# A Mamba layer's second-half convolution, divided between VectorE and GpSimd

## The edit

VectorE takes over blocks 0 to 2 of the second half with its fused operation: blocks 0 and 1 after the diagonal matrices and ahead of its copy of B and C, block 2 ahead of its first input term. GpSimd keeps block 3. The semaphore conv_done still counts four blocks.

```diff
-                def conv(m):
-                    dve.wait_ge(S["xs_copied"], m + 1)
-                    um = U[:, m, 0:HALF].rearrange("p (b t) -> p b t", b=2)
+                def conv(m, n=0):
+                    dve.wait_ge(S["xs_copied"], NBLK * n + m + 1)
+                    um = U[:, m, n * HALF:(n + 1) * HALF].rearrange("p (b t) -> p b t", b=2)
                     for k in range(DCONV - 1):
-                        tap = dve.scalar_tensor_tensor(out=um, in0=XS[0][:, m, :, k:k + L], scalar=conv_w[:, m, k:k + 1],
+                        tap = dve.scalar_tensor_tensor(out=um, in0=XS[n][:, m, :, k:k + L], scalar=conv_w[:, m, k:k + 1],
                                                        in1=um, op0=ALU.mult, op1=ALU.add)
...
-                            tap.then_inc(S["half_done"], 1)
+                            tap.then_inc(S["half_done" if n == 0 else "conv_done"], 1)
...
                 g.then_inc(S["diag_ready"], 1)
+                dve.wait_ge(S["const_ready"], 2)
+                conv(0, 1)
+                conv(1, 1)
                 dve.wait_ge(S["dbl_ps"], 2)
...
+                conv(2, 1)
                 input_term(0)
...
                 pool.wait_ge(S["const_ready"], 2)
-                for m in range(NBLK):
-                    pool.wait_ge(S["xs_copied"], NBLK + m + 1)
...
+                m = NBLK - 1
+                pool.wait_ge(S["xs_copied"], NBLK + m + 1)
+                um = U[:, m, HALF:].rearrange("p (b t) -> p b t", b=2)
+                part = HC[:, 0, 0:HALF].rearrange("p (b t) -> p b t", b=2)
+                for k in range(DCONV - 1):
+                    step(pool.tensor_scalar(part, XS[1][:, m, :, k:k + L], conv_w[:, m, k:k + 1], None, ALU.mult))
+                    tap = pool.tensor_tensor(um, um, part, ALU.add)
+                    if k < DCONV - 2:
+                        step(tap)
+                    else:
+                        tap.then_inc(S["conv_done"], 1)
                 pool.wait_ge(S["conv_done"], NBLK)
```

## What the kernel has to compute

```python
xz = x @ W_in.T;  xs, z = split(xz, 2)            # 512 channels each
u  = silu(sum(conv_w[:, k] * shift(xs, 3 - k) for k in range(4)) + conv_b)
dt, Bm, Cm = split(u @ W_x.T, [128, 144])
dt = softplus(dt @ W_dt.T + b_dt)
h[t] = exp(dt[t] * A) * h[t - 1] + dt[t] * Bm[t] * u[t]
y[t] = (h[t] * Cm[t]).sum(states) + D * u[t]
out  = (y * silu(z)) @ W_out.T
```

## The kernel as it stood

| what | before |
| --- | --- |
| median of 3 runs | 1194.17 us (1192.51 to 1195.98) |
| the profiled execution | 1193.77 us, span 1191.8 us |
| busy: PE, DVE, ACT, POOL | 86%, 62%, 53%, 44% |
| GpSimd's convolution, first start to last end | 19.36 to 57.32 us |
| ScalarE's copies of the last two blocks end (xs_copied 7 and 8) | 32.58 and 33.73 us |
| granted TensorE clock, 34 to 42 us | 1.00 |
| granted TensorE clock, 48 to 57.4 us | 0.52 |
| granted TensorE clock, 60 to 68 us and 76 to 86 us | 0.57 and 0.50 |
| granted TensorE clock, 94 to 102 us | 1.00 |
| VectorE busy, 68 to 76 us and 76 to 86 us | 7.61 and 9.21 us |

### One profiled run, no edit

One profiled execution on the slowest core, in us unless ns is written; L12 is line 12 of the kernel. 1 busy time (PEld: TensorE's weight loads), 2 busy tenths in 40 slices (PEclk: granted clock), 3 DMA queues, 4 the chain that ended last, 5 costly groups with the idle time before them and its releaser, 6 DMA issues.

```text
span 1191.8 us, 14636 instructions
## 1 busy us (share of the span) xinstructions
PE 1019.7 (86%) x4522; PEld 668.5 (56%) x4522; DVE 744.1 (62%) x1708; ACT 626.7 (53%) x1595; POOL 525.1 (44%) x726
## 2 busy tenths in 40 slices
PE   7789877876878899898899989988998899998880
PEld 2446555765444347553466746665666556664770
DVE  3689789894787113797477547655766566535334
ACT  6778779980545311435667356735675456510341
POOL 3988788890153831123424262325332433015342
PEclk9859888998887999998999989999999999998895
DMA  3133322231980000100000000000000000003983
GB/s 112 38 133 90 99 86 63 91 116 40 358 246 1 1 1 1 33 1 1 1 1 1 1 1 0 2 1 1 1 1 1 0 1 1 1 1 137 301 252 106
DMA packets 36764, 69.10 MB, mean 58 GB/s; under 512 B 3848, under 2 KB 21260, under 8 KB 35920
## 3 DMA queue, kind: packets, MB, share of 16 engines
q1 hardware_dynamic: 33856, 63.43, 16.8%
q0 software_dynamic: 2256, 4.21, 1.0%
q10 hardware_dynamic: 576, 0.52, 0.1%
HBM read 58.69 MB, written 17.72 MB: 64 GB/s over the span
## 4 chain that ended last, share of the span: by engine, by line
PE 44%; DVE 23%; ACT 7%; issue 7%; POOL 5%; DMA 2%; SPq 0%; ACTq 0%; POOLq 0%; DVEq 0%
PE psum L1030 6%; PE psum L1054 5%; PE psum L956 5%; PE psum L782 5%; PE psum L922 4%; DVE arena L1960 4%; DVE arena L1971 3%; PE psum L1043 3%; POOL arena L2279 3%; PE psum L1125 2%; ACT arena L1346 2%; PE psum L790 2%; DVE arena L1798 2%; DVE arena L1939 2%; DVE arena L1933 2%
## 5 line engine op out<-in xcount | busy, mean ns | idle before, releaser
L2279 POOL TENSOR_TENSOR arena<-arena 128x1024 f32<-128x1024 f32 x64 | 155.1, 2445 | 31.4 <-PE psum L615 18.5
L2323 POOL TENSOR_TENSOR arena<-arena 128x512 f32<-128x512 f32 x48 | 52.8, 1100 | 250.9 <-DVE arena L1939 250.6
L1960 DVE TENSOR_REDUCE arena<-psum 128x1 f32<-128x512 f32 x128 | 87.9, 687 | 63.5 <-PE psum L1030 63.4
L1054 PE MATMUL psum<-arena 128*128 128x256 f32 x512 | 122.2, 380 | 5.6 <-ACT arena L1536 5.6
L1030 PE MATMUL psum<-arena 128*128 128x512 f32 x256 | 125.3, 616 | 0.0
L1054 PEld LDWEIGHTS psum<-arena 128*128 128x128 f32 x512 | 96.3, 189 | 45.0 <-issue 26.9
L1536 ACT ACTIVATE arena<-psum 128x512 f32<-128x512 f32 x128 | 74.2, 598 | 60.5 <-PE psum L1043 58.7
L1521 ACT ACTIVATE arena<-psum,arena 128x512 f32<-128x512 f32 x128 | 98.6, 782 | 7.9 <-DVE arena L1962 7.8
L1759 DVE TENSOR_TENSOR_SCAN arena<-arena,psum 128x1024 f32<-128x1024 f32 x39 | 88.1, 2275 | 22.5 <-PE psum L635 18.7
L1933 DVE TENSOR_TENSOR arena<-arena 128x512 f32<-128x512 f32 x48 | 34.1, 709 | 92.6 <-issue 38.4
L1043 PE MATMUL psum<-arena 128*128 128x128 f32 x512 | 75.7, 278 | 16.4 <-DVE arena L1971 12.5
(11 more groups left out here) (291 smaller groups left out, 2179.8 us busy)
## 6 DMA issues: line engine op xcount, KB each, us to landing
arena<-bc_rows SPq DMA_DIRECT2D x64, 256.0 KB, 3.2
arena<-experts_of SPq DMA_DIRECT2D x31, 384.0 KB, 4.2
experts_of<-in_moe SPq DMA_DIRECT2D x3, 2048.0 KB, 23.6
arena<-in_attn SPq DMA_DIRECT2D x1, 5408.0 KB, 25.0
rows_of<-arena SPq DMA_DIRECT2D x1, 3983.5 KB, 43.0
arena<-in_ffn SPq DMA_DIRECT2D x1, 3136.0 KB, 10.2
arena<-in_in SPq DMA_DIRECT2D x4, 512.0 KB, 5.8
arena<-in_ctx SPq DMA_DIRECT2D x1, 2048.0 KB, 9.6
```

The costliest lines, as they stand in the source:

```text
L1054: mm = pe.matmul(psum[:, 6, 0:L], v[:, (h // 4) * HD:(h // 4 + 1) * HD], PT5[:, kt, :], start=(kt == 0), stop=(kt == KT - 1))
L1960: step(dve.tensor_reduce(nmax[:, g % 4:g % 4 + 1], bank(2 * (h % 2) + m), AX.X, ALU.max, negate=True))
L2279: pool.tensor_tensor(HC[:, it % 3, :].rearrange("p (m t) -> p m t", m=2), H[:, it % 3, :].rearrange("p (m t) -> p m t", m=2), CB[:, it % 4 ...
```

## Forecast, written ahead of the run

The prediction took GpSimd's convolution of four blocks to bound the start of the scan steps; removing TensorE's 2.43 us wait brings the fifth scan and the kernel 2.4 us earlier, forecast 1191.6 us, range 1188.2 to 1195.0.

## On the chip

About level: a run takes 0.3% less time than it did.

The kernel after takes 1191.23 us, the median of 19 runs (1187.67 to 1195.23), against 1194.17 us before (19 runs, 1191.57 to 1200.78). The ratio is 0.997, with a 95% interval of 0.9959 to 0.9981: 0.3% faster, 3.6 us by the ratio (2.3 to 4.9 us). The profiled execution took 1190.25 us, with a span of 1188.1 us.

The account below looks back on a forecast made before the run.

Parts of the forecast that it names:

- The direction, the engine that waits and the place: At the start of the scan steps, TensorE's 2.43 us wait for GpSimd's first product goes; the kernel gets faster.
- The terms of the sum: From first product to fifth scan: TensorE's 2.43 us wait goes, the queue keeps its length, the fifth scan starts 2.4 us earlier.
- the queue behind the pause: TensorE's B spread and turning of the fifth term: clock at half, 0.52 granted, so their length stays the same.
- if the clock rose sooner: TensorE no longer pausing might raise its clock sooner; VectorE, already full, would gain perhaps 1 us more.
- the 2.1 us that were forecast: The fourth scan, released by the same GpSimd product, moves up by about 2.1 us.
- That the gain would last: After the fifth scan VectorE scans with hardly a gap, so what is won there should last.
- That VectorE's blocks fit into its waits: Two blocks, 4.8 us, fit VectorE's 7.90 us wait; the third fits 2.58 us before the input term, with 1.16 us slack.
- The other side: Slower case, chance 0.10: VectorE's third and GpSimd's last block delay each other beyond 1.16 us slack, first scan 1.3 us late.
- the rest of the way to 1198 us: Slower case's end near 1198 us: besides the first scan's delay, later steps fall out of pace with the half clock.

## Review

### Why the prediction was right, and which term was mis-sized

The main cause of the 0.3%: before, GpSimd's four blocks of convolution held back its first product of state and C, and TensorE, which takes its work in order, stood idle for 2.43 us until that product came and then did most of the next steps at half clock. After, the product is there first, and these steps run at full clock. With GpSimd kept as busy as before by spare work, and VectorE still convolving three blocks, the kernel took 1194.96 us (1194.59 us before on that chip, ratio 1.0003): the gain is gone when GpSimd's first product is late again.

- The forecast was 1191.6 us, on a gain of about 2.4 us; measured were 1191.23 us, and 3.6 us less by the ratio of 0.997 (2.3 to 4.9 us). The direction, the engine that waits and the place held. That 1191.6 us lies so near the measured median is partly luck: the two medians differ by 2.94 us, and one term was sized too small. The terms of the sum give 2.4 us, while 1191.6 us is 2.57 us below 1194.17 us; what makes up the rest was not said.
- The term that was mis-sized is the queue behind the pause. The prediction took TensorE's clock there as half in either kernel, so that the steps behind the first sum of a product, the spread of B over the partitions and the turning (transposing) of the fifth step's input term, would keep their length, and allowed perhaps 1 us if the clock rose sooner. In fact first sum, spread and turning together took 65.15 - 59.80 = 5.35 us before and 62.14 - 58.88 = 3.26 us after, 2.1 us less. The granted clock of before, read in windows of 1 us, was 0.52 from 56 to 57 us, 1.00 from 57 to 60 us, in TensorE's pause, 0.69 from 60 to 61 us and 0.50 from 61 us on. The means of 0.52 over 48 to 57.4 us and 0.57 over 60 to 68 us leave the pause out, and the second hides this fall in its first microsecond and a rise in its last (0.90 from 67 to 68 us). Spare transposes in that wait, in the kernel before and with GpSimd as late as ever, took 1.8 us off the way from the first to the fifth scan (20.58 to 18.74 us) and gave a ratio of 0.9982 (0.9965 to 0.9998). So by the traces, one for each kernel, about half of the gain (1.8 of 4.0 us) is the clock that the wait cost, and the rest is put down to the wait itself. The times agree, but the interval of that run (0.2 to 4.2 us less) is too wide to show the split.
- The sum from the first to the fifth scan, by rows: 2.4 us of pause and 2.1 us of faster queue, less 0.45 us, since in the trace after the clock was at half already, and not at full as before, when TensorE transposed the second part of dt times u right behind the start of the first scan (1.11 us, 0.66 us before; 1.11 or 1.12 us in the other four profiles too). That makes 4.0 us, the distance that was read (20.58 to 16.57 us), to within 0.1 us. For the same reason the fourth scan moved up by 1.6 us against the first, and not by the 2.1 us that were forecast.
- That the gain would last held: from the first scan to the start of VectorE's last gate (its multiplication behind the last scan) it was 270.44 - 44.66 = 225.8 us before and 266.75 - 45.67 = 221.1 us after, 4.7 us less. Some of it moved on the way: 4.0 us at the ninth scan, 3.6 us at the tenth. The reason given, that VectorE scans with hardly a gap behind the fifth scan, was too strong: from 66 to 258 us it still waited 20.9 us before, 13.6 us of them for TensorE's turned terms, and from 63 to 258 us 17.8 us after. Why the gain lasted nevertheless is not shown.
- That VectorE's blocks fit into its waits held. With the three blocks left out the kernel took 1190.68 us, nothing measurable less (ratio 0.9965, 0.9953 to 0.9976, against 0.997, 0.9959 to 0.9981, with them), and the first scan's wait of 1.16 us for ScalarE stands in all three kernels, before, after and without them.
- The other side, VectorE's third block and GpSimd's last one holding each other up, happened but was paid out of waits: the third block took 42.60 - 39.08 = 3.5 us where 2.3 us is usual, and the wait ahead of the first input term shrank from 2.58 to 0.68 us. The price put on this side does not follow from its rows: a doubled block, 2 x 2.36 = 4.7 us, against 2.58 us of wait and 1.16 us of slack would delay the first scan by about 1.0 us and not 1.3 us, and the rest of the way to 1198 us had no term.
- The gain goes by whether GpSimd's first product is there in time, and not by the work moved: with one block on VectorE, and GpSimd through with three at 53.66 us, the kernel took 1189.50 us (0.9957, 0.9942 to 0.9972), no slower than with three moved. How late that product may come is not shown.

### What to carry to other kernels

An engine that works in order can pay for a late operand twice, as TensorE did here: once the wait (2.43 us), and once the work behind the wait at the lower clock (2.1 us). Ask, for work that is moved off a helper engine, at what moment its consumer comes to the first result; moving more than that moment needs brought nothing measurable here, one block doing as much as three. Read a granted clock in windows as short as the step, since a mean over 8 us can hide two changes of level.

### What the runs showed of the hardware that was not expected

TensorE's clock fell after some short pauses at full clock and not after others. It stood at 1.00 through the pause of 2.43 us before and of 2.01 us with GpSimd kept busy, and was at half by 61 and by 63 us, 1.2 and 1.9 us into the work behind it. After a pause of 2.68 us a little later the moment differed: with VectorE's part left out the clock fell between 64 and 65 us (0.81), while the work came back at 64.70 us; in the kernel after (pause from 63.0 to 65.7 us) it was at 0.51 from 66 to 67 us; with the spare transposes it was still at 1.00 until 70 us, 1.8 us into the work. Behind the 0.74 us left with the spare transposes it stayed at 1.00, and so it did behind 2.26 us in the kernel after (96.1 to 98.35 us), until 104 us at least. So the length of one pause alone didn't tell whether or when the clock fell. The Trainium skill, "TensorE: Matmul & The Clock Gate", section "HAM oscillation — how this bites in real kernels", tells that waits for DMA inside a loop send the clock back so that the work behind each wait runs slow; in the waits for GpSimd here the trace agrees, with spread and turning at 2.07 and 1.97 us behind the pause and 1.12 and 1.09 us without one.

VectorE and GpSimd stretched each other in places where both read from SBUF. A tap on VectorE took 0.75 us as a rule and up to 1.64 us beside GpSimd's last block; GpSimd's multiplication took 1.57 us undisturbed and up to 2.54 us beside VectorE (with the spare transposes, 40.20 us); VectorE's fused softplus operation of 1,024 columns took 2.31 us before, and 1.22 us after, with GpSimd silent until its last 0.2 us. The Trainium skill, "SBUF — State Buffer", section "SBUF: two separate sides", says that GpSimd shares one pair of ports with VectorE, that a VectorE operation with two inputs in SBUF needs it against a GpSimd operation that reads SBUF, and that whichever starts first holds it for its whole instruction; these stretches agree with that. A tap on GpSimd, as two operations, took about 3.0 us from start to start, four times VectorE's 0.75 us.
